# A graph network's last layer: the tile loop unrolled, its deviation chain cut into pieces and spread over later tiles

### Which function is being tuned?

```python
def _layernorm(x, axis=-1, eps=1e-05):
    m = jnp.mean(x, axis=axis, keepdims=True)
    v = jnp.var(x, axis=axis, keepdims=True)
    return (x - m) / jnp.sqrt(v + eps)
...
    def _L3_gnn_ref(node_feats, adj_matrix, w_self, w_neigh):
        adj_f = adj_matrix.astype(node_feats.dtype)
        s = adj_f @ node_feats[:, 0]
        has_neigh = jnp.sum(adj_matrix, axis=1) > 0
        s = jnp.where(has_neigh, s, jnp.zeros_like(s))
        neigh_term = s[:, None] * jnp.sum(w_neigh, axis=1)[None, :]
        return jax.nn.relu(node_feats @ w_self.T + neigh_term)
...
    x = _layernorm(x + _L3_gnn_ref(x, adj, L3_gnn_w_self, L3_gnn_w_neigh), axis=-1)
```

### What was edited?

The batches, four of eight tiles before, become six of four tiles and four of two, and all loops are written out, so that every address is a constant. The chain on VectorE is cut in three: `spread_of` (variance plus epsilon, reciprocal) runs after the round in which the batch's last tile is aggregated, `newton` (three operations) one round later and `factors` (two operations) another round later. It has seven operations where it had ten. ScalarE takes the square root at a fixed distance, and begins to scale a batch five rounds after its last tile, one tile per round. The small buffers of a batch are slices of ones that hold all tiles. On TensorE the transposes of tiles 0 and 1 stand ahead of the matmuls that finish the neighbour sum.

```diff
--- before.py
+++ after.py
@@ -1754,7 +1754,10 @@
         GROUP = 4
         COLS = 32
         HALF = T // 2
-        BATCH = 8
+        BATCHES = [4] * 6 + [2] * 4
+        FIRST = [sum(BATCHES[:b]) for b in range(len(BATCHES))]
+        ENDING = {FIRST[b] + n - 1: b for b, n in enumerate(BATCHES)}
+        LATE = 5
         ys = carve(0, T * D).rearrange("p (t n) -> p t n", n=D)
         b3 = T * D
         vp = carve(b3, T * COLS // 2).bitcast(BF16).rearrange("p (t n) -> p t n", n=COLS)
@@ -1776,14 +1779,12 @@
         vb = carve(b3, PARTS * T // 2).bitcast(BF16).rearrange("p (t m) -> p t m", m=PARTS)
         sb3 = carve(b3 + 48, PARTS * T // 2).bitcast(BF16).rearrange("p (m n) -> p m n", n=T)
         b3 += 96
-        mv3, w3, r3 = carve(b3, 2 * BATCH), carve(b3 + 16, BATCH), carve(b3 + 24, BATCH)
-        b3 += 32
         assert b3 <= 13376
         CHUNK = 8
         BN3 = [stat[:, 0:6], stat[:, 6:12]]
 
-        def of_batch(ap, b):
-            return ap[:, bass.ds(b * BATCH, BATCH)]
+        def of_batch(ap, b, width=1):
+            return ap[:, width * FIRST[b]:width * (FIRST[b] + BATCHES[b])]
 
         with nc.Block() as block:
             @block.sync
@@ -1831,14 +1832,6 @@
                         mm = pe.matmul(ps[:, 6, at:at + GROUP], srow[:, at * P // GROUP:(at + GROUP) * P // GROUP],
                                        cf[:, C_SEL:C_SEL + GROUP], start=True, stop=True)
                 mm.then_inc(u3["s_col"], 1)
-                pe.wait_ge(u3["parts"], T // CHUNK + 3)
-                for b in range(2):
-                    for j in range(HALF):
-                        for m in range(PARTS):
-                            mm = pe.matmul(ps[:, b, j * T:(j + 1) * T], hotT[:, b * HALF + j, :], sb3[:, m, :],
-                                           start=(m == 0), stop=(m == PARTS - 1))
-                    mm.then_inc(u3["s_col"], 1)
-
                 def turn(t, v, b):
                     pe.wait_ge(u3["norm"], t + 1)
                     for k in range(KD):
@@ -1855,17 +1848,20 @@
                     mm.then_inc(u3["proj"], 1)
 
                 turn(0, 0, 0)
-                for j in range(X3B):
-                    turn(j + 1, (j + 1) % 2, (j + 1) % X3B)
-                    project(j, j % 2)
-                with pe.Fori(1, T // X3B - 1) as i:
-                    for j in range(X3B):
-                        turn(i * X3B + (j + 1), (j + 1) % 2, (j + 1) % X3B)
-                        project(i * X3B + j, j % 2)
-                for j in range(X3B):
-                    if j < X3B - 1:
-                        turn(T - X3B + j + 1, (j + 1) % 2, (j + 1) % X3B)
-                    project(T - X3B + j, j % 2)
+                turn(1, 1, 1)
+                pe.wait_ge(u3["parts"], T // CHUNK + 3)
+                for b in range(2):
+                    for j in range(HALF):
+                        for m in range(PARTS):
+                            mm = pe.matmul(ps[:, b, j * T:(j + 1) * T], hotT[:, b * HALF + j, :], sb3[:, m, :],
+                                           start=(m == 0), stop=(m == PARTS - 1))
+                    mm.then_inc(u3["s_col"], 1)
+
+                project(0, 0)
+                for t in range(1, T):
+                    if t + 1 < T:
+                        turn(t + 1, (t + 1) % 2, (t + 1) % X3B)
+                    project(t, t % 2)
 
             @block.scalar
             def _(act):
@@ -1897,36 +1893,33 @@
                     y = ys[:, bass.ds(t, 1), 0:D].rearrange("p a n -> p (a n)")
                     act.activation(y, y, ACT.Identity, bias=nm3[:, bass.ds(t, 1)], scale=rt3[:, bass.ds(t, 1)]).then_inc(u3["out_ready"], 1)
 
-                def body(t, j, v):
+                def body(t):
                     act.wait_ge(u3["turned"], t + 1)
-                    act.activation(x3T[v], ps[:, 2 + v, 0:D], ACT.Copy).then_inc(u3["x3T"], 1)
+                    act.activation(x3T[t % 2], ps[:, 2 + t % 2, 0:D], ACT.Copy).then_inc(u3["x3T"], 1)
 
                 def root(b):
                     act.wait_ge(u3["var"], b + 1)
-                    act.activation(r3, r3, ACT.Sqrt).then_inc(u3["root"], 1)
-
-                def batch(b):
-                    for j in range(BATCH):
-                        t = b * BATCH + j
-                        body(t, j, j % 2)
-
-                        if not (isinstance(t, int) and (t < 2 or t - 2 + X3B >= T)):
-                            normalize(t + (X3B - 2), (j - 2) % X3B)
-                        if j == 1 and not (isinstance(b, int) and b == 0):
-                            act.wait_ge(u3["scaled"], b)
-                        if j >= 1 and not (isinstance(b, int) and b == 0):
-                            scale((b - 1) * BATCH + j - 1)
-                    if not (isinstance(b, int) and b == 0):
-                        scale((b - 1) * BATCH + BATCH - 1)
-                    root(b)
-
-                batch(0)
-                with act.Fori(1, T // BATCH - 1) as b:
-                    batch(b)
-                batch(T // BATCH - 1)
-                act.wait_ge(u3["scaled"], T // BATCH)
-                for j in range(BATCH):
-                    scale(T - BATCH + j)
+                    act.activation(of_batch(vr, b), of_batch(vr, b), ACT.Sqrt).then_inc(u3["root"], 1)
+
+                scaled = 0
+                for t in range(T + LATE):
+                    if t < T:
+                        body(t)
+                    if 2 <= t and t - 2 + X3B < T:
+                        normalize(t - 2 + X3B, (t - 2) % X3B)
+                    if t - 2 in ENDING:
+                        root(ENDING[t - 2])
+                    if t - LATE in ENDING:
+                        act.wait_ge(u3["scaled"], ENDING[t - LATE] + 1)
+                        ready = t - LATE + 1
+                    elif t < LATE:
+                        ready = 0
+                    if scaled < ready:
+                        scale(scaled)
+                        scaled += 1
+                while scaled < T:
+                    scale(scaled)
+                    scaled += 1
 
             @block.vector
             def _(dve):
@@ -2005,51 +1998,53 @@
                     dve.sem_inc(paced, 1)
                     dve.bn_stats(BN3[v], y_of(t)).then_inc(u3["stats"], 1)
 
-                def aggregate(t, j, v):
+                def aggregate(t):
                     dve.wait_ge(u3["stats"], t + 1)
                     dve.sem_inc(paced, 1)
-                    dve.bn_aggr(mv3[:, 2 * j:2 * j + 2], BN3[v]).then_inc(u3["norm_out"], 1)
-
-                def batch(b):
-
-                    for j in range(BATCH + 1):
-                        t = b * BATCH + j
-                        if j < BATCH:
-                            add_term(t, j % 2)
-                        if j:
-                            stats(t - 1, (j - 1) % 2)
-                        if j < BATCH:
-                            combine(t, j % X3B)
-                        if j:
-                            aggregate(t - 1, j - 1, (j - 1) % 2)
-
-                    st = Steps(dve, u3["batch"], b * 8, paced)
-                    mv = mv3.rearrange("p (t n) -> p t n", n=2)
-                    m, va = (mv[:, :, n:n + 1].rearrange("p t o -> p (t o)") for n in range(2))
-                    r, w, rt, nm = r3, w3, of_batch(rt3, b), of_batch(nm3, b)
-                    dve.wait_ge(u3["norm_out"], b * BATCH + BATCH)
-                    st(dve.tensor_scalar(w, va, EPS, None, ALU.add))
-                    st.wait()
-                    dve.reciprocal(r, w).then_inc(u3["var"], 1)
+                    dve.bn_aggr(mv2[:, 2 * t:2 * t + 2], BN3[t % 2]).then_inc(u3["norm_out"], 1)
+
+                bt = Steps(dve, u3["batch"], 0, paced)
+
+                def spread_of(b):
+
+                    va = of_batch(mv2, b, 2).rearrange("p (t n) -> p t n", n=2)[:, :, 1:2].rearrange("p t o -> p (t o)")
+                    dve.wait_ge(u3["norm_out"], FIRST[b] + BATCHES[b])
+                    bt(dve.tensor_scalar(of_batch(newt, b), va, EPS, None, ALU.add))
+                    bt.wait()
+                    dve.reciprocal(of_batch(vr, b), of_batch(newt, b)).then_inc(u3["var"], 1)
+
+                def newton(b):
+                    w, r = of_batch(newt, b), of_batch(vr, b)
                     dve.wait_ge(u3["root"], b + 2)
-                    st(dve.tensor_tensor(w, w, r, ALU.mult))
-                    st.wait()
-                    st(dve.tensor_tensor(w, w, r, ALU.mult))
-                    st.wait()
-                    st(dve.tensor_scalar(w, w, -0.5, 1.5, ALU.mult, ALU.add))
-                    st.wait()
-                    st(dve.tensor_scalar(w, w, -1.0, None, ALU.mult))
-                    st.wait()
-                    st(dve.scalar_tensor_tensor(out=rt, in0=w, scalar=-1.0, in1=r, op0=ALU.mult, op1=ALU.mult))
-                    st(dve.tensor_tensor(w, w, r, ALU.mult))
-                    st.wait()
-                    st(dve.tensor_tensor(nm, m, w, ALU.mult))
```

(35 more changed lines are left out.)

### Where does the old version spend its time?

How to read it: one execution, slowest core, us unless ns; L and a number is a source line. 1 busy time by engine, 2 the same in 40 slices (tenths; PEclk the granted TensorE clock), 3 DMA queues, 4 the chain that set the end, 5 groups by cost and what they waited for, 6 DMA issues and landing times. The chain is left out here.

```text
span 1011.1 us, 15050 instructions
## 1 busy us (share of the span) xinstructions
PE 804.5 (80%) x4576; PEld 528.2 (52%) x4576; DVE 701.8 (69%) x2231; ACT 342.1 (34%) x946; POOL 431.1 (43%) x434
## 2 busy tenths in 40 slices
PE   6979999999999999327877879973767677869872
PEld 5735555555555544116665667742655455545651
DVE  4688788788888861447888899945455688771863
ACT  0513423233233333200112223332644465531663
POOL 1410000000000037777777777528777777500245
PEclk9999999999999999658889999985778999987976
DMA  9676796877875133556788889823459966441012
GB/s 290 72 73 106 128 130 132 127 122 141 128 118 123 65 80 101 157 157 198 239 259 274 284 279 304 286 89 117 123 165 194 209 180 180 143 136 60 32 58 78
DMA packets 82241, 155.11 MB, mean 153 GB/s; under 512 B 17394, under 2 KB 46068, under 8 KB 82161
## 3 DMA queue, kind: packets, MB, share of 16 engines
q0 software_dynamic: 31120, 95.06, 44.9%
q1 hardware_dynamic: 51040, 59.10, 17.2%
HBM read 184.24 MB, written 34.73 MB: 217 GB/s over the span
## 5 line engine op out<-in xcount | busy, mean ns | idle before, releaser
L500 PE MATMUL ps<-s_region,s_adj 128*128 128x512 f16 x1024 | 244.3, 382 | 0.0
L1197 POOL DMA_INDIRECT s_region<-x,s_region x143 | 153.1, 1071 | 70.5 <-issue 44.0
L500 PEld LDWEIGHTS ps<-s_region,s_adj 128*128 128x128 fp8e4 x1024 | 98.2, 98 | 114.9 <-issue 20.0
L1197 POOL DMA_INDIRECT s_region<-rows,s_region x133 | 133.2, 1002 | 45.2 <-issue 41.7
L1558 PE MATMUL ps<-s_region,s_cf 128*128 128x256 f32 x350 | 95.7, 429 | 43.6 <-ACT s_region L1591 43.2
L293 POOL DMA_DIRECT2D s_adj<-in_adj_tiles x32 | 17.2, 539 | 261.8 <-PE ps L427 232.0
L1558 PEld LDWEIGHTS ps<-s_region,s_cf 128*128 128x128 f32 x350 | 71.9, 216 | 65.6 <-ACT s_region L1591 52.6
L1621 DVE CUSTOM_DVE_ANT_0 ps<-s_region 128x256 f32<-128x256 f32 x175 | 68.9, 457 | 51.6 <-DMA s_region<-x,s_region 39.9
L1591 ACT ACTIVATE s_region<-s_region 128x256 f32<-128x256 f32 x175 | 73.3, 495 | 1.0
L1799 POOL DMA_INDIRECT out_x<-s_region x32 | 31.2, 976 | 96.4 <-ACT s_region L1898 93.7
L1287 PE MATMUL ps<-s_region,s_cf 128*128 128x256 f32 x266 | 68.4, 411 | 0.0
(11 more groups left out here) (262 smaller groups left out, 1602.1 us busy)
## 6 DMA issues: line engine op xcount, KB each, us to landing
s_adj<-in_adj_tiles POOLq DMA_DIRECT2D x38, 512.0 KB, 8.8
rows<-s_region SPq DMA_DIRECT2D x32, 264.0 KB, 2.4
s_region<-in_xx SPq DMA_DIRECT2D x32, 256.0 KB, 5.6
rows<-s_region SPq DMA_DIRECT2D x32, 256.0 KB, 3.0
s_adj<-in_xT SPq DMA_DIRECT2D x4, 1024.0 KB, 9.4
x<-s_comb SPq DMA_DIRECT2D x32, 128.0 KB, 3.8
q<-s_weights SPq DMA_DIRECT2D x32, 128.0 KB, 4.2
s_region<-x SPq DMA_DIRECT2D x32, 128.0 KB, 2.4
```

The source lines that it names most:

```text
L500: mm = pe.matmul(BANK_A[a % 2], adj8[:, a, c, :], xp[:, c, :], start=(c == 0), stop=(c == T - 1))
L1197: pool.indirect_dma_start(out=out_ap, out_offset=None, in_=src, in_offset=bass.IndirectOffsetOnAxis(ap=idx, axis=0), bounds_check=last, oo ...
```

### How long did it take before?

| | |
|---|---|
| median of 3 runs | 1008.54 us (1006.03 to 1009.81) |
| the profiled execution's own time | 1012.91 us |
| its span in the profile | 1011.1 us |
| busy in the span: PE, DVE, ACT, POOL | 804.5, 701.8, 342.1, 431.1 us |

### What was expected?

VectorE was taken to set the tile loop's pace while TensorE runs at 2.4 GHz. Savings of 7.5 - 2 + 3 + 0.5 = 9 us off 1008.5 gave 999.5 us, range 995 to 1005.

### Did it help?

Faster: a run takes 0.92% less time than it did.

The changed kernel takes 999.49 us (median of 6 runs, 998.35 to 1002.58); the kernel before, timed beside it, 1009.80 us (6 runs, 1006.03 to 1010.69). The ratio is 0.9908 with a 95% interval of 0.9885 to 0.9932: faster by 0.9%, against a forecast of 999.5 us.

The account below looks back on a forecast made before the run.

Parts of the forecast that it names:

- VectorE's stop at the three batch borders: Last layer's tile loop: VectorE stops at three inner batch borders, 4.7 us above the pace each; the change takes this away.
- The forecast for the loop: Last layer's tile loop: 7.5 us saved by borders against smaller chains, less 2 us for falling clock.
- 19 us of borders taken away: Three batch borders, each 4.7 us above pace plus 1.7 us for two slow tiles behind it, together 19 us, go.
- 11.5 us of smaller chains added: VectorE, seven small operations per batch at 1.4 us; about eight batches' worth before the last tile cost 11.5 us.
- 2 us of slow clock: Tile loop: 2 us taken off the saving for stretches in which TensorE's granted clock still falls.
- unrolled code with fixed addresses I count as nothing: Loops written out with constant addresses: claimed to save nothing.
- The end: GpSimd's last scatters: about eight remain but start about where the last statistics are, not 3 us after; 3 us saved.
- Two transposes ahead of the neighbour-sum matmuls: TensorE ahead of the tile loop: turning two tiles before the neighbour-sum matmuls saves 0.5 us.
- The strongest way to slower: Tile loop: small operations keep TensorE partly idle, clock at 0.50, nearly every tile 2.13 us, 1015 us total; slower: 0.05.

### Why the prediction came out at the right time, and where its account was wrong

**The main cause.** The gain is 9 to 10 us of 1009.8 and has two parts. The first, nearly half, is VectorE's loop written out: that alone took the kernel from 1008.1 to 1003.4 us (ratio 0.9958, 0.9935 to 0.9980), and with TensorE's and ScalarE's loops written out as well it took 1005.1 us beside 1009.3 (0.9962, 0.9944 to 0.9980). The second, some 5 us, comes with the new order and the smaller batches: with all loops written out but the old order and batches it was 1005.1 us, with the new ones and the chain still in one piece 1000.5 us, in the same session. The traces don't put this second part at the borders. From the kernel with all loops written out to the changed one, the end (from the last tile's first VectorE operation to the last scatter) falls from 14.07 to 11.55 us and the stretch ahead of the loop from 26.02 to 24.86 us, but the loop itself (31 pitches, a pitch being the time from one tile's first VectorE operation to the next tile's) grows from 48.54 to 50.29 us; before it was 55.93 us. In the loop, then, writing out alone gives more than the whole change. These are single traces, and they make the written-out loops worth 7 to 8 us where the medians have 4 to 5.

**What the new order is worth at a border.** At equal batch size it shows: four batches of eight in the new order ran the 31 pitches in 42.49 us, against 48.54 us with written-out loops and the old order. Ten small batches spend 7.8 us on going from 42.49 to 50.29 us, and get back 4.9 us at the end (16.40 to 11.55 us). Spreading the chain over rounds, around which the change is built, was worth 0.1 us in a batch of four (6.43 against 6.55 us). With the chain in one piece VectorE's stop was already down from 5.05 to 2.80 us: 0.8 us because the last tile's statistics no longer run alone ahead of the chain but alternate with the next tile's operations, 0.6 us because the chain is shorter, and 0.8 us because nothing stands between the chain's end and the next tile. Of these 2.25 us, writing out the loops alone had 0.83 (4.22 us for the same border).

**The forecast was that VectorE's stop at the three batch borders goes.** It did. The pitch over a border was 5.05 to 5.94 us before, and the largest pitch after is 2.31 us. That VectorE's stop set the time, and not ScalarE's order, was shown on the kernel before: with the square root moved behind the next two copies, TensorE waited 2.38 us for VectorE in place of the copy, and the time stayed (ratio 1.0016, 0.9994 to 1.0038).

**The forecast for the loop was 5.5 us saved: 19 us of borders taken away, 11.5 us of smaller chains added (eight at 1.4 us, which make 11.2), and 2 us of slow clock.** The traces show 5.64 us (55.93 to 50.29), but this nearness is in part luck. Above 31 tiles at 1.25 us the loop held 17.2 us before, not 19, as the longest of the three borders had stood for all of them; after, it holds 11.5 us, with no slow clock but around its first tile. A saving put 1.8 us too high and a loss put 2 us too high cancelled. The chain's size was also miscounted: before, it has nine operations on VectorE, with the square root as the tenth, and seven after.

A batch costs what was forecast: 6.43 us for four tiles and 3.97 us for two, at 1.25 us a tile, leave 1.43 and 1.47 us. But it is not VectorE's seven operations alone, as the forecast had it. The timeline of the changed kernel, VectorE, ScalarE and TensorE around a square root:

```profile
961.54 0.17 DVE L2012 TENSOR_SCALAR s_region<-s_region 128x4 f32<-128x4 f32 x1
961.75 0.18 DVE L2014 RECIPROCAL s_region<-s_region 128x4 f32<-128x4 f32 x1
...
961.96 0.20 ACT L1902 ACTIVATE s_region<-s_region 128x4 f32<-128x4 f32 x1 [1.03 <-DVE s_region L2014]
...
962.57 0.36 ACT L1898 ACTIVATE s_region<-ps 128x256 f32<-128x256 f32 x1
...
962.98 1.13 PE L1847 MATMUL ps<-s_weights,s_region 128*128 128x256 f32 x4 [1.21 <-ACT s_region L1898]
...
963.36 0.17 DVE L2023 TENSOR_SCALAR s_region<-s_region 128x4 f32<-128x4 f32 x1
```

ScalarE has stood idle when the square root comes (1.03 us ahead of 961.96, its release the reciprocal at 961.75). Its copy of the next transposed tile waits behind the root and a scaling, to 962.57; TensorE's projection waits 1.21 us for that copy, and VectorE 0.62 us for the projection (its operation at 964.15 us). ScalarE's waits, the total in us, times and longest:

```profile
ACT s_region L1902 <- DVE s_region L2014: 12.6, 10, 2.2
```

The ten square roots hold ScalarE 12.6 us, 3.9 of them for the last two, at 980.30 and 983.12 us. Between two of them it runs with no gap at 1.25 us a tile (a copy, a normalization and a scaling). So in the changed kernel the batch's cost is a chain of waits through three engines. That shortening VectorE's chain alone would not return it is argued from these rows; no run tried it, and none moved the square root in the changed kernel.

**The step that failed: "unrolled code with fixed addresses I count as nothing".** Writing out VectorE's loop alone is worth 4.7 us in the medians, nearly half of the whole. Three things of it can be seen in the traces: 0.81 us from a chain's end to the next tile before, 0.35 us with this loop written out (0.20 us with all three); seven pitches between borders in 8.26 us instead of 9.05; and a granted clock of 0.86 from the first border on before, 1.00 with the loop written out. Whether the loop's branch or its run-time addresses cost this is open, as no run separates them. The prediction had put the whole 4.7 us of a border down to a stop that only the new order takes away. Its sum came near because it counted all of the borders' cost as removed, which the change does, by whichever part.

**The forecast for the clock, 2 us lost to stretches at 1.2 GHz, was too much.** From 932 us to the last projection the clock was 1.00; only the first tiles were slow, a first pitch of 1.71 us. Before, TensorE waited up to 3.65 us at a border, its clock fell to 0.50 behind each, and the next one or two pitches were up to 2.13 us. The Trainium skill ("TensorE: Matmul & The Clock Gate", section "HAM oscillation — how this bites in real kernels") describes this pattern: matmuls that wait between bursts come back at the low clock and pay for it at each burst. The trace of before agrees. TensorE's projection behind the longest wait, before and then with VectorE's loop written out:

```profile
963.33 2.07 PE L1854 MATMUL ps<-s_weights,s_region 128*128 128x256 f32 x4 [3.65 <-ACT s_region L1902]
```

```profile
958.39 1.12 PE L1854 MATMUL ps<-s_weights,s_region 128*128 128x256 f32 x4 [3.34 <-ACT s_region L1902]
```

The second wait, 3.34 us, kept 1.00, while one of 3.14 us before and one of 2.97 us with all loops written out were followed by a fall to 0.50, so the wait's length alone doesn't tell what the clock will do.

**The end: 3 us forecast, 2.58 us measured** (14.13 to 11.55). Nine scatters start behind the last tile's first operation in both kernels, at 1.27 us each when one follows the other. What is saved is a gap, the scatter of the first of the last eight tiles, before and after:

```profile
996.73 0.97 POOL L1799 DMA_INDIRECT out_x<-s_region  x1 [2.99 <-ACT s_region L1898]
```

```profile
982.55 0.97 POOL L1800 DMA_INDIRECT out_x<-s_region  x1 [0.30 <-issue]
```

Before, the last eight scatters began behind the last chain, 5.2 us after the last tile's first operation; after, they begin 2.4 us after it, beside the last tile's statistics. Batches of four at the end did the same (11.46 us); it did not take batches of two.

**Two transposes ahead of the neighbour-sum matmuls: 0.5 us forecast, 0.95 us in the traces.** The four traced kernels that have it took 23.44 to 24.86 us from the neighbour sum to the first tile, the four without it 24.60 to 26.02 us, so the two ranges overlap a little. It wasn't run alone, and the size stays open.

**The strongest way to slower, a clock that stays at 0.50 for 1015 us, did not occur.** TensorE waits 1.4 us at most in the loop now, and none of the four traces with the new order shows a fall inside it.

What stays open: what in VectorE's written-out loop keeps the clock up. In the one trace with all three loops written out it fell once, at the second border; with VectorE's alone, never. Two single traces can't say which is usual. Open too is how the second part of the gain splits between the end, the stretch ahead and the batches, as the stretches of single traces don't add up to the medians.

### What carries over to other kernels?

A stop at a batch border is several costs laid over each other: the last tile's statistics running alone, the chain, the hardware loop's own work, and a clock that falls behind them. Write out the hardware loop of the bounding engine first and time that alone, before restructuring the work around it. Small batches make a short end only by paying their fixed cost in the loop: four batches of eight ran the 31 pitches in 42.49 us and the end in 16.40 us, six of four and four of two in 50.29 and 11.55 us, and the sums are within 3 us.

### What did the runs show of the hardware?

A hardware loop of only four passes on VectorE, over 32 tiles of 1.25 to 1.3 us each, with the run-time addresses in it, was worth 4.7 us when written out (1008.12 to 1003.44 us). Waits of TensorE of 2.97 and 3.14 us were followed by a granted clock of 0.50 in two traces, and one of 3.34 us by 1.00 in a third. Moving one semaphore-bound operation past two others on an in-order engine changed which engine was named as the releaser of a wait and left the time where it was (1009.35 us beside 1009.31 us).
